# Expert stage of a fused attention and mixture-of-experts block: gates multiplied into the middle layer, down projection with stationary weights in two column tiles

## The diff under test

The fp32 weights `w2s` become the stationary operand of the down projection and `hid` the moving one, so that all experts sum in PSUM. Blocks with an even number write rows 0 to 63 of bank 5, blocks with an odd number rows 64 to 127; a matmul with a folding matrix (`K_FOLD`) adds the two halves and turns them back to token rows (step "D"). Since the gates now have to be in `hid` ahead of that sum, they are split into bf16 halves (`gate_hl`), transposed (step "gturn"), spread over the hidden rows by a matmul with a selection matrix (`gate_rows`, one PSUM bank), and multiplied into `hid` by VectorE (`gate`). Gate products of all three chunks follow the up steps from step 11 on, 33 of them in 24 steps. The block-split copies of w2 and their preparation on GpSimd go. The positions of the next entry's steps are moved, and the chunks' results leave per chunk.

```diff
@@ -77,18 +78,12 @@
     return min(P, ROWS - c * P)
 
 
-def w2_blocks():
-
-
-    out, blk = [], 0
-    for c in range(NC):
-        e0, e1 = c * P // HID, (c * P + rows_of(c) - 1) // HID
-        out.append((c, e0, e1 - e0 + 1, blk))
-        blk += e1 - e0 + 1
-    return out, blk
-
-
-W2B, NBLK = w2_blocks()
+NUP = 3 * NC
+GATE_AT = [NC + m * 24 // NUP for m in range(NUP)]
+DOWN_GROUPS = [(0, 1), (2, 3), (4, 5), (6, 7), (8, 9), (10,)]
+DOWN_AT = {(t, g): GATE_AT[t * NC + cs[-1]] + 2 for t in range(3) for g, cs in enumerate(DOWN_GROUPS)}
+OUT_AT = [DOWN_AT[t, len(DOWN_GROUPS) - 1] + 1 for t in range(3)]
+GTURN_AT = NC - 1
 
 A1_S = [(0, 384), (384, 768), (768, TOK)]
 
...
@@ -142,10 +137,10 @@
 X_END = [[("aosplit1", 0)], [("turn2", 0)], [("proj", 0), ("proj", 1)], [("ln2a", 0)], [("ln2b", 0)],
          [("ln2c", 0)], [("ln3a", 0)], [("ln3b", 0)], [("ln3c", 0)]]
 Y_MID = [[("aosplit2", 0)], [("turn4", 0)], [("wo", 0), ("wo", 1)], [("rmsa", 0)], [("rmsb", 0)], [("turn5", 0)], [("router", 0)]]
-MOE = [[("up", t, c)] for t in range(3) for c in range(NC)]
-MOE_END = [[("down", m) for m in range(a, a + 3)] for a in range(0, 3 * NC, 3)]
-WEIGHTS = [[("wa", 0)], [("wt", 0), ("wt", 1)], [("wt", 2), ("wt", 3)], [("w2blocks", 0)], [("rel", 0)],
-           [("wt", 4), ("wt", 5)], [("wt", 6)], [("w2", 0)], [("w2", 1)], [("w2", 2)]]
+MOE = [[("up", n)] + [("gturn", 0)] * (n == GTURN_AT) + [("D", t) for t in range(3) if OUT_AT[t] == n]
+       for n in range(OUT_AT[-1] + 1)]
+WEIGHTS = [[("wa", 0), ("sel", 0)], [("wt", 0), ("wt", 1)], [("wt", 2), ("wt", 3)], [("rel", 0)],
+           [("wt", 4), ("wt", 5)], [("wt", 6)], [("w2", 0)], [("w2", 1)]]
 
 A1_LATE = 5
 
...
@@ -191,24 +186,24 @@
 MID_AT = [2, 6, 14, 18, 24, 30, 36]
 TOK_AT = [0, 16, 30]
 X_AT = [0, 2, 4, 4, 5, 11, 12, 14, 17, 18, 20, 22, 24, 27, 30, 33]
-NEXT_AT = [19, 21, 25, 28, 30, 32, 32, 35, 39, 43]
...
@@ -281,7 +276,8 @@
         w_tok = sb("w_tok", [P, HALF, 2, C])
         wa_hi, wa_lo = sb("wa_hi", [P, 256], BF16), sb("wa_lo", [P, 256], BF16)
         wt_hi, wt_lo = sb("wt_hi", [P, NWT * P], BF16), sb("wt_lo", [P, NWT * P], BF16)
-        w2s = sb("w2s", [P, NBLK * C])
+        w2s = sb("w2s", [P, NC, C])
+        sel = sb("sel", [P, NC * P], BF16)
         rel_hi, rel_lo = sb("rel_hi", [P, BIAS_W], BF16), sb("rel_lo", [P, BIAS_W], BF16)
...
@@ -320,7 +316,8 @@
         gate_l, gate_p, gate_e, gate_m, gate_w = (sb(n, [P, NT, NE]) for n in ("gate_l", "gate_p", "gate_e", "gate_m", "gate_w"))
         gate_s = sb("gate_s", [P, 6, NT])
         silu = sb("silu", [P, 3, CW])
-        gated, gsum = sb("gated", [P, NE * C]), sb("gsum", [P, C])
+        gate_hl, gt = sb("gate_hl", [P, NT, 2 * NE], BF16), sb("gt", [P, TOK], BF16)
+        dt = sb("dt", [P, CW])
         hid = sb("hid", [P, 2, NC, CW])
 
...
@@ -684,10 +685,53 @@
                                                         wt(wgt, W_ROUTER, NE), start=(wgt is wt_hi), stop=(wgt is wt_lo))
                         last.then_inc(s_job, 1)
 
-                    def up(t, c):
-
-
-                        n, (a, z), r = t * NC + c, chunk_cols(t), rows_of(c)
+                    def gturn(_):
+
+                        pe.wait_ge(s_gw, 1)
+                        for part, tiles in enumerate(PARTS):
+                            _, o = job("gturn", part)
+                            for k, i in enumerate(tiles):
+                                w = tokens(i)
+                                last = nc.tensor.transpose(o[0:2 * NE, P * k:P * k + w], gate_hl[0:w, i, :], identb[0:w, 0:w])
+                            last.then_inc(s_job, 1)
+
+                    def gate_rows(m):
+
+                        (t, c), r = divmod(m, NC), rows_of(m % NC)
+                        a, z = chunk_cols(t)
+                        if m == 0:
+                            for part in range(2):
+                                taken(pe, "gturn", part)
+                        else:
+                            pe.wait_ge(s_g, m)
+                        nc.tensor.matmul(bank[4][0:r, 0:z - a], sel[:, c * P:c * P + r], gt[:, a:z], start=True, stop=True).then_inc(s_gb, 1)
+
+                    def down(t, g):
+
+                        cs, (a, z) = DOWN_GROUPS[g], chunk_cols(t)
+                        pe.wait_ge(s_g, t * NC + cs[-1] + 1)
+                        if g == 0 and t >= 1:
+                            pe.wait_ge(s_dt, t)
+                        for c in cs:
+                            r, r0 = rows_of(c), C * (c % 2)
+                            last = nc.tensor.matmul(bank[5][r0:r0 + C, 0:z - a], w2s[0:r, c, :], hid[0:r, t % 2, c, 0:z - a],
+                                                    start=(c < 2), stop=(c >= NC - 2))
+                        last.then_inc(s_dn, 1)
+
+                    def D(t):
+
+                        pe.wait_ge(s_dt, t + 1)
+                        o, _ = job("D", t)
+                        for k, i in enumerate(range(CHUNK_TILES * t, CHUNK_TILES * (t + 1))):
+                            w = tokens(i)
+                            last = nc.tensor.matmul(o[0:w, C * k:C * k + C], dt[:, P * k:P * k + w], const[:, K_FOLD:K_FOLD + C],
+                                                    start=True, stop=True)
+                        last.then_inc(s_job, 1)
+
+                    def up(n):
+
+
+                        gates = [m for m in range(NUP) if GATE_AT[m] == n]
                         if n == 0:
                             pe.wait_ge(s_red, plan.scores)
                             pe.wait_ge(s_exp, plan.exps)
@@ -695,40 +739,31 @@
                             pe.wait_ge(s_ao2, NT)
                             if "S1" in plan.names:
                                 pe.wait_ge(s_ao1, NT)
-                        last_use = max((m for m in range(n) if pair(m) == pair(n)), default=None)
-                        if last_use is not None:
-                            pe.wait_ge(s_u, last_use + 1)
-                        for k, first in ((0, W_ONE), (1, W_THREE)):
-                            dst = bank[2 * pair(n) + k][0:r, 0:z - a]
-                            nc.tensor.matmul(dst, wt(wt_hi, first + c, r), ht_m[:, a:z], start=True, stop=False)
-                            last = nc.tensor.matmul(dst, wt(wt_lo, first + c, r), ht_m[:, a:z], start=False, stop=True)
-                        last.then_inc(s_ab, 1)
-                        if t >= 1:
-                            for m in range(3 * c, 3 * c + 3):
-                                down_piece(t - 1, m)
-
-                    def down_piece(t, m):
-
-
-                        i, (c, e0, ne, blk) = CHUNK_TILES * t + m // NC, W2B[m % NC]
-                        w, dst, r = tokens(i), bank[4 + i % 2], rows_of(c)
-                        if m == 0:
-                            pe.wait_ge(s_u, (t + 1) * NC)
-                        if c == 0:
-                            if i >= 2:
-                                pe.wait_ge(s_res, i - 1)
-                        q0 = P * (i % CHUNK_TILES)
-                        last = nc.tensor.matmul(dst[0:w, C * e0:C * (e0 + ne)], hid[0:r, t % 2, c, q0:q0 + w],
-                                                w2s[0:r, C * blk:C * (blk + ne)], start=(c == 0), stop=(c == NC - 1),
-                                                skip_group_check=True)
-                        if c == NC - 1:
-                            last.then_inc(s_w2, 1)
+                        for m in gates[:1]:
+                            gate_rows(m)
+                        if n < NUP:
+                            (t, c), r = divmod(n, NC), rows_of(n % NC)
+                            a, z = chunk_cols(t)
+                            last_use = max((m for m in range(n) if pair(m) == pair(n)), default=None)
+                            if last_use is not None:
+                                pe.wait_ge(s_u, last_use + 1)
+                            for k, first in ((0, W_ONE), (1, W_THREE)):
+                                dst = bank[2 * pair(n) + k][0:r, 0:z - a]
+                                nc.tensor.matmul(dst, wt(wt_hi, first + c, r), ht_m[:, a:z], start=True, stop=False)
+                                last = nc.tensor.matmul(dst, wt(wt_lo, first + c, r), ht_m[:, a:z], start=False, stop=True)
+                            last.then_inc(s_ab, 1)
+                        for m in gates[1:]:
+                            gate_rows(m)
+                        for t in range(3):
+                            for g in range(len(DOWN_GROUPS)):
+                                if DOWN_AT[t, g] == n:
+                                    down(t, g)
 
                     steps = {
                         "fold": fold, "wt": weights, "w2": w2_weights,
                         "tok": tok, "tokT": tokT, "stack1": stack1, "stack2": stack2, "S1": S1, "T1": T1, "E1": E1, "V1": V1,
                         "S2": S2, "T2": T2, "E2": E2, "V2": V2, "X2": X2,
```

(148 more changed lines are left out.)

29 lines of the change are left out of this document (17 added, 12 removed).

## The computation

```python
flat = _rmsnorm(x, ln2_w).reshape(-1, Cx)
probs = jax.nn.softmax(flat @ router_w.T, axis=-1)
tp, ti = jax.lax.top_k(probs, TOPK)
tp = tp / (jnp.sum(tp, axis=-1, keepdims=True) + 1e-09)
weights = jnp.sum(tp[..., None] * jax.nn.one_hot(ti, NE, dtype=flat.dtype), axis=1)
out = jnp.zeros_like(flat)
for e in range(NE):
    hh = jax.nn.silu(flat @ w1[e].T) * (flat @ w3[e].T)
    out = out + weights[:, e:e + 1] * (hh @ w2[e].T)
return x + out.reshape(Bx, Tx, Cx)
```

## The kernel as it stood

| | us |
|---|---|
| median of 3 runs (range) | 931.95 (915.93 to 936.31) |
| profiled execution's own span | 909.4 |
| TensorE matmul busy | 730.3 (80%) |
| TensorE weight load busy | 515.4 (57%) |
| VectorE busy | 516.4 (57%) |
| ScalarE busy | 347.0 (38%) |
| GpSimd busy | 137.4 (15%) |
| mean granted TensorE clock | 0.876 of full |

### Profiler output for the unedited kernel

How to read it: one execution, slowest core, us unless ns; L and a number is a source line. 1 busy time by engine, 2 the same in 40 slices (tenths; PEclk the granted TensorE clock), 3 DMA queues, 4 the chain that set the end, 5 groups by cost and what they waited for, 6 DMA issues and landing times. The chain is left out here.

```text
span 909.4 us, 17936 instructions
## 1 busy us (share of the span) xinstructions
PE 730.3 (80%) x7151; PEld 515.4 (57%) x7159; DVE 516.4 (57%) x1178; ACT 347.0 (38%) x794; POOL 137.4 (15%) x251
## 2 busy tenths in 40 slices
PE   6669973478999877678999888787999787876596
PEld 6346752335666556535766557545777476454276
DVE  0453325565534498665534588675534797753566
ACT  0242222435533435335533435335533442354431
POOL 4220005100102132000102132000003130000200
PEclk9758976569999989969999879969999899698699
DMA  9304000050000000050000000000000000000000
GB/s 177 78 18 77 1 1 0 1 95 2 1 2 1 1 1 1 14 96 2 1 2 1 1 1 1 13 1 3 2 1 1 1 1 13 1 2 1 1 1 13
DMA packets 23710, 14.43 MB, mean 16 GB/s; under 512 B 14410, under 2 KB 23370, under 8 KB 23626
## 3 DMA queue, kind: packets, MB, share of 16 engines
q1 hardware_dynamic: 16426, 10.86, 6.6%
q10 hardware_dynamic: 7200, 2.39, 1.6%
HBM read 12.16 MB, written 1.09 MB: 15 GB/s over the span
## 5 line engine op out<-in xcount | busy, mean ns | idle before, releaser
L1215 DVE TENSOR_REDUCE pmax<-bank 128x1 f32<-128x384 f32 (+8 forms) x348 | 185.4, 539 | 207.5 <-PE bank L584 88.5
L874 ACT ACTIVATE pt<-bank 128x512 f32<-128x512 f32 (+4 forms) x328 | 143.0, 463 | 118.3 <-PE bank L604 35.4
L703 PE MATMUL bank<-ht_m,wt_hi 128*128 128x384 bf16 (+3 forms) x264 | 89.3, 345 | 32.2 <-DVE hid L1368 31.6
L721 PE MATMUL bank<-w2s,hid 128*128 128x128 f32 (+4 forms) x792 | 105.4, 278 | 0.4 <-DVE hid L1368 0.4
L628 PE MATMUL bank<-fk,fq 128*32 128x352 bf16 (+6 forms) x232 | 87.4, 382 | 21.6 <-PEq L1401 10.3
L721 PEld LDWEIGHTS bank<-w2s,hid 128*128 128x128 f32 (+2 forms) x792 | 101.0, 189 | 5.6 <-DVE hid L1368 0.9
L906 ACT ACTIVATE silu<-bank 128x384 f32<-128x384 f32 (+2 forms) x132 | 59.5, 464 | 99.8 <-PE bank L704 99.3
L614 PE MATMUL bank<-v,pt 128*128 128x65 f32 (+3 forms) x648 | 88.9, 282 | 2.7 <-ACT pt L874 2.7
L704 PE MATMUL bank<-ht_m,wt_lo 128*128 128x384 bf16 (+3 forms) x264 | 88.3, 341 | 0.0
L649 PE MATMUL bank<-fqm,fk 128*128 128x128 bf16 (+1 forms) x720 | 69.7, 214 | 20.0 <-ACT pt L874 17.8
L614 PEld LDWEIGHTS bank<-v,pt 128*128 128x128 f32 (+3 forms) x648 | 78.7, 188 | 11.6 <-issue 4.6
(11 more groups left out here) (221 smaller groups left out, 1245.8 us busy)
## 6 DMA issues: line engine op xcount, KB each, us to landing
xs<-in_x SPq DMA_DIRECT2D x8, 1024.0 KB, 11.0
hid<-in_w ACTq DMA_DIRECT2D x4, 320.0 KB
out_dram<-res SPq DMA_DIRECT2D x4, 192.0 KB, 2.3
pt<-bias_ext SPq DMA_DIRECT2D x1, 576.0 KB, 5.7
const<-in_const ACTq DMA_DIRECT2D x1, 404.5 KB, 3.1
pt<-in_w ACTq DMA_DIRECT2D x1, 340.0 KB, 13.0
hid<-in_tok_w SPq DMA_DIRECT2D x1, 288.0 KB
out_dram<-res SPq DMA_DIRECT2D x4, 64.0 KB, 1.7
```

The lines of the kernel that those rows point to most:

```text
L703: nc.tensor.matmul(dst, wt(wt_hi, first + c, r), ht_m[:, a:z], start=True, stop=False)
L721: last = nc.tensor.matmul(dst[0:w, C * e0:C * (e0 + ne)], hid[0:r, t % 2, c, q0:q0 + w], w2s[0:r, C * blk:C * (blk + ne)], start=(c == 0), ...
L874: nc.scalar.activation(pt[0:kw, g % PT_RING, 0:m * w], bank[2 + g % 2][0:kw, 0:m * w], ACT.Exp, scale=scale_).then_inc(s_exp, 1)
L1215: nc.vector.tensor_reduce(parts[:, n:n + 1], bank[g % 2][0:w, 0:cols[1] - cols[0]], AX.X, ALU.max).then_inc(s_red, 1)
```

## Timing with the edit

The edit cost 7.8% of the run time.

The changed kernel is slower: 986.19 us median of 4 runs (982.82 to 989.59) against 931.32 us (915.93 to 936.31). The ratio is 1.078, 95% interval 1.074 to 1.081. Some executions of the kernel before, and some of two experiments, ran at a lower clock; the medians of the kernel before include them, while the ratios, and the times given for those two experiments, leave them out.

A forecast was written before the change was run, and what follows sets the result against it. The prediction counted VectorE first, as TensorE waits for its late `hid`. It summed -4 us in each of three interleaved passes, +1 us in the last and -1 us at start-up to about -12 us: 921 us, range 896 to 948.

The forecast's parts named there:

- the wait on the one gate bank: Expert stage: TensorE waits for a VectorE gate product in nine steps with two gates, about 1 us each, partly hidden.
- VectorE's sum: Expert stage, per pass: about 17.5 us removed, about 17 us of gate products and 1 to 2 us added; net about +1 us.
- TensorE's sum: Expert stage, per pass: down projection from 26 us to 12 to 24, broadcasts, turns and folds +6 to 8; net about -7 us.
- The path: Time along the expert passes: about -4 us in each of three interleaved, +1 in the last, start-up -1; about -12 us.
- the gate turn: Expert stage: turning the gates costs 2 us once, set against the shorter tail.
- the better case: The three interleaved passes, forecast at about -4 us each, against +1 us in the last pass.
- The tail: Exposed end of the last pass, where TensorE works 6.68 of 9.5 us; claimed to shrink by about 5 us.
- the fold-out: Expert stage, VectorE work added per pass: 1 to 2 us, together with gate splitting.
- the start-up: Start-up of the kernel: claimed 1 us shorter, as one term of the forecast sum.
- The other side: Expert stage: chains of broadcast, gate product, next up projection fully exposed; 4 to 6 us lost per pass, about 950 us; slower by over 2% 0.24.

## Review

### Why the prediction was wrong

I forecast 921 us, about 12 us faster, in a range of 896 to 948 us; it came out at 986 us, 7.8% slower (interval 7.4% to 8.1%). The forecast was wrong in its sign, and the time lies outside the range. The step that failed is the wait on the one gate bank: I had put it at about 1 us in nine steps of each pass, partly hidden, and so left a net gain of 4 us in each interleaved pass. It costs 8 to 14 us in every pass.

**Main cause.** The gate broadcasts go through one PSUM bank. TensorE may write the next only when VectorE has multiplied with the last, and VectorE can multiply only when it is written. Both engines work through their queues in order, so each of the 132 gates is a round trip during which either queue can be held up by other work at its head. In the trace TensorE's weight loads for broadcasts wait 92.3 us for gate products, and in one place the matmuls stand still for 4.13 us while VectorE works through the next entry's rotary products and a layer norm. With all broadcasts and all products kept but neither waiting for the other (the products taken from a fixed tile, so without the gates), the ratio fell from 1.078 to 1.024: the round trip is worth about 49 of the roughly 71 us (7.8% of 917 us, the time before beside that run). With only one broadcast a pass it fell to 1.012. In the profiled executions about half of what the waits cost is TensorE's idle time (217.6 us against 195.2 us without the waits). The other half is busy time of the same instructions (766.0 against 741.7 us), at a mean granted clock of 0.850 against 0.865. How much of that half is the clock and how much is less overlap of neighbouring records, no run tells.

The Trainium skill's page "PSUM — Partial Sum Buffer", section "PSUM bank collisions raise a hardware error", says that a write of one engine and an access of another to the same bank and partitions have to be kept apart even where the columns differ. By that rule the 128 free columns beside a 384-column broadcast are no second buffer. No run here shows it.

**VectorE's sum: right.** I had nine tile reductions per pass going and 33 gate products coming, net +1 us per pass. VectorE's busy time rose by 3.9 us over four passes. But I had counted VectorE first, as the engine that bounds the stage, and it was not its sum that counted: with VectorE busy 517.4 us, within 3 us of the changed kernel's, the run without the waits was 49 us faster. Even in the trace of before TensorE was the busier of the two in one of the two windows that I had gone by (18.29 against 17.57 of 20 us), and VectorE itself waited 31.4 us for silus.

**TensorE's sum: partly right, too hopeful.** I had 12 to 24 us per pass for the down matmuls, with 12 us in the sum, and they take 67.1 / 4 = 16.8 us. The two column tiles do overlap. These timeline rows of the kernel after are two matmuls in a pair, and the single one of the last block, both where the granted clock was 1.00:

```profile
948.51 0.87 PE L717 MATMUL bank<-hid,w2s 128*64 128x384 f32 x4
...
952.85 0.86 PE L717 MATMUL bank<-hid,w2s 80*64 80x384 f32 x2
```

Four records of a pair end after 0.87 us, two records of one matmul after 0.86 us. The Trainium skill's page "TensorEngine Tiling (Array Packing)", section "When to Use Tiling", gives two-fold column tiling for 64 columns of weights, and the trace agrees. The broadcasts, however, fill 47.7 us, turn and fold another 15.3 (12.1 for the folds, 3.2 for the turns), together 15.8 us per pass where I had 6 to 8. Some of those records overlap others, so this is not their cost in time: 33 broadcasts a pass that nobody waits for cost 12 us over the whole kernel against one a pass, 3 us per pass. Still, TensorE's 7 us per pass were not saved: its busy time rose from 730.3 to 766.0 us, 7.5 us of it in the up matmuls (177.6 to 185.1 us), which are the same instructions; the kernel's mean granted clock was 0.850 where it was 0.876.

**The path: the step that failed.** I saw the tie to the one bank, but placed it in "nine steps with two gates, about 1 us each, partly hidden", plus 2 us for the gate turn. Placing one gate in every step, which removes all such steps, shortened the matmuls' waits from 45.0 to 30.5 us, but left 103 waits of 82.1 us in all at the weight loads (92.3 us before that edit), and the kernel at ratio 1.060. Every broadcast can wait, the single ones too.

I had also taken the interleaved passes for the better case, at -4 us each with the chain "partly hidden". They were the worse: their expert stages grew by 25.0, 22.8 and 16.9 us, the last one by 8.8 us. Of that the waits, by the run that has all broadcasts and no waits, are 14.3, 13.7 and 10.6 us, and 8.3 us in the last. With in-order queues the other work doesn't fill the waits; in the place shown by the 4.13 us it stands between broadcast and product and makes them longer. The rest, 10.8, 9.1 and 6.3 us, is there without the waits too, so the forecast of -4 us fails even apart from them; in the last pass that rest is 0.5 us. Before, TensorE's next job after the up matmuls was a down piece of the chunk before, whose operand had long been ready (0.4 us of waiting in all), and an up step waited only for a `hid` product two or three steps back (31.6 us in all).

**The tail and the fold-out.** I had the last pass at +1 us in all with a tail 5 us shorter. It was 9 us longer. With one broadcast a pass the last stage took 50.5 us where before it took 54.3, so the gain existed, and the broadcasts with their round trip took it. The 1 us that I gave the start-up did not come: the first expert stage begins at 301.3 us before and 301.4 us after. The fold-out was in my sum only as VectorE time. As a chain of copy, fold and addition it costs more: without it for two of three chunks the kernel took 975.24 us, 1.2% of the time before less.

**The other side.** I gave the exposed chains as the way to a slower kernel, at 4 to 6 us per pass and 950 us. The mechanism was right and the size was not: the stages grew by 9 to 25 us each, 8 to 14 us of that by the waits. The 950 us also lay outside the range that I gave.

**Left open.** With one broadcast a pass the kernel is still 1.2% slower than before, though its last stage is shorter, and with all broadcasts and no waits 2.4%. The fold-outs are about 1.2%, but their effect was measured beside the round trip and not without it, and the moved positions of the next entry's steps were not tried alone. Ahead of the half-width weight loads of the down projection the weight load stood 19.8 us in 63 places waiting for nothing that the profile shows; no run separates what that costs. Nor did any kernel give the broadcasts a second PSUM bank: that it would win back the 49 us is not shown. Copying each broadcast on to a buffer by ScalarE did not: 965.71 to 978.31 us, ratio 1.066 (interval 1.057 to 1.075), with TensorE's broadcasts waiting for the copies instead.

### What to carry to other kernels

When a change puts a product into the middle of a pipeline, count the buffers between the two engines as carefully as their busy times: one buffer that A fills and B drains joins two in-order queues step by step, and whatever stands in either queue is then paid by both. Work of another stage interleaved between such steps can lengthen the loop rather than hide it: here the waits cost 10.6 to 14.3 us in the passes with such work and 8.3 us in the one without. The old form was good for a reason that no busy time shows: the down pieces used operands that were ready a chunk earlier. And what a wait costs need not show as idle time alone: compare the busy time of the same instructions, and the granted clock, with and without it.

### What the runs showed of the hardware

The pair of column tiles took as long as a single matmul (0.87 against 0.86 us), in fp32 and at a granted clock of 1.00. Behind a pause of TensorE of 4.13 us the granted clock fell from 1.00 to 0.63 and 0.52 in the next two stretches of 2 us, and came back to 1.00 in the third; a 288-column matmul took 0.29 us at the one level and 0.45 us at the other. And the order of the same instructions around one bank moved the kernel by 33 us: swapping up and gate within the step gave 1018.73 us against 986.19 us, with VectorE's busy time at 517.5 and 520.3 us.
